# The first expert block begins before the token table is made, beside the last batch's routing

## The chip, the core and the metric

The kernel runs on one core of one Trainium2 chip. The metric is device time in microseconds, the median of three runs of one launch. A core has TensorE (PE, matrix products into eight PSUM banks), VectorE (DVE), ScalarE (ACT), GpSimd (POOL) and SyncE (SP); each has its own instruction stream, and they wait for one another by semaphores. Bulk transfers are issued from SP, ACT and POOL queues and carried by 16 DMA engines.

## The reference

Eight batches of 512 tokens with 256 features go through an AdaLN block: linear attention without softmax (32 heads of 8), a group norm over each head, a projection, a residual; then a mixture of experts.

```python
h = _layernorm(x) * (1 + ca) + sa
x = x + ga * attention(h)                       # qkv, k^T v per head, group norm, out projection
h = _layernorm(x) * (1 + cb) + sb
logits = h @ gate_w.T                           # 4096 tokens, 8 experts
weights, selected = phi_routing(logits)         # two experts per token
for e in range(8):
    g = silu(h @ w1[e].T) * (h @ w3[e].T)       # 256 -> 1024
    out = out + wte[:, e:e + 1] * (g @ w2[e].T) # 1024 -> 256
x = x + gb * out
```

## The kernel before

**Two stages.** The attention stage is a software pipeline over the eight batches (0 to 7). A step `i` works on several of them: queries and keys of `i+1`, context of `i`, second norm and transposes of `i-1`, routing of `i-2`. The last steps, 7, 8 and 9, have nothing new to fetch, so they run the routing of batches 5, 6 and 7. Routing computes logits (PE, L456), the best two experts and the jitter masks (DVE), the rank of each token within its expert (PE, `ranks`, L511, which waits for `mk_r`), and then `routed` (DVE): row numbers (`slot`), weights, and the running fill level `base` of each expert's region. With the slots known, POOL scatters the batch's rows to `xg` in DRAM, eight indirect DMAs for each batch. Each expert has a region there, and `pad` fills 512 empty rows behind its last one.

**The expert stage.** For each expert it works through blocks of 512 rows, then tails of 128. A block is: `turn` (eight PE transposes of the loaded `rows` into banks 6 and 7), `turned` on ACT (`xhi`, the high part) and on DVE (`xlo`, the rest), `up` (96 products of 128x512 into banks 0 to 3, in three parts: high by high, low weights by high, high by low), silu on ACT, product on DVE, split into `hhi` and `hlo`, and `down` (96 products of 128x256 into banks 4 to 7). The outputs `ysb` are scattered with an add by POOL. The turn of the next rows stands between `up` and `down` of the present ones. `row_ld` counts row loads, `xh_r` and `xT_r` the two halves of `turned`.

**Weights.** An expert's weights come in eight chunks of 768 columns into `raw`; ACT makes the high part `whi`, DVE the low part `wlo` (`low_chunk` for expert 0, `prepare` later), and each `wlo` counts `wp_l`. Once `wlo` is made, the chunk of `raw` is free and is refilled for the next expert, by SP (`refill`) for expert 1 and by ACT from then on. Chunks 0 to 5 hold all of w1 and w3, chunks 5 to 7 w2.

**The table.** How many blocks and tails each expert has is known only when batch 7 has been routed. DVE makes a table of four words from `base` by 16 short dependent instructions (L1109 to L1128), and signals `tab_r`. Every engine loads the four words into registers (`experts`, L98) and computes from each the counts and the starting numbers of two experts. All engines do this before their first block.

**The order around the change.** SP: six refills of `raw`, then the flag `short` (L384, set when expert 0 has under 512 rows after batch 5; then the first load has to wait for all scatters), the wait for the scatters of batches 0 to 5, the load of the first 512 rows, the pad, two refills, the table. PE, at its end: ranks of batch 7, eight filler products (`keep_busy`, whose results nobody reads), a wait for `sl_r` (batch 7 routed), the turn, four fillers, the table, the first block. DVE: routing of batch 7, the table, low chunks 6 and 7, `xlo`. ACT: the second norm of batch 7 in step 7, ahead of its copies of batch 6's transposes.

Of the kernel before, what the change touches and what calls it, by code (L numbers as in the profile page):

```python
# [16 lines left out]
P = 128  # L17
# [18 lines left out]
WC = 3 * KH * F // NCH  # L36
EPS = 1e-5
# [3 lines left out]
def constants():  # L41
# [12 lines left out]
        "half": np.full((P, NJ), -0.5),  # L54
    }
# [35 lines left out]
def experts(eng, tab, expert):  # L91


    def blocks(v, full, tails):
        again = ((v >> 2) & 15).with_bounds(min_val=0, max_val=B * S // BLK - 1)
        return again, v & (NT - 1), full + tails, full * NT + tails

    v = [eng.value_load(tab[0:1, m:m + 1], min_val=0, max_val=32 * 32 * 4096 - 1) for m in range(E // 2)]  # L98
    for m in range(E // 2):
        full, tails = v[m] >> 17, (v[m] >> 12) & 31  # L100
        again, tail, g0, t0 = blocks(v[m], full, tails)
        expert(2 * m, 0, True, again, tail, g0, t0)
        expert(2 * m + 1, 1, m < E // 2 - 1, *blocks(v[m] >> 6, full + again + 1, tails + tail))


def adaln_moe_kernel(nc, x, modc_in, modb_in, attp, cst, we, out):
    _, CW = constants()
    ctx = ExitStack()
    with ctx:
# [211 lines left out]
        def _(sp):  # L321
# [58 lines left out]
            refill(0, NCH - 2)  # L380
# [5 lines left out]
            with sp.If(short < 1):  # L386
                load_rows(0, 0)
            sp.wait_ge(pad_r, 1)
# [7 lines left out]
            sp.wait_ge(tab_r, 1)  # L396

            def expert(e, half, more, again, tail, g0, t0):

                for s in scat_end:  # L400
                    sp.wait_ge(s, 128)
# [19 lines left out]
            experts(sp, tab, expert)  # L421
# [3 lines left out]
        def _(pe):  # L425
# [18 lines left out]
            def step(i, q):  # L444
# [116 lines left out]
                if cur and not nxt:  # L561
                    keep_busy(18)
                if prv:
# [20 lines left out]
            def expert(e, half, more, again, tail, g0, t0):  # L584
                hi, lo, full = whi[half], wlo[half], again + 1
                hold(pe, wp_l, (e + 1) * NCH)
# [66 lines left out]
                with pe.Fori(0, full) as k_:  # L653
                    g = g0 + k_
# [3 lines left out]
                    pe.wait_ge(y_r, t0 + k_ * NT + 1)  # L658
                    turn(g + 1)
                    for t in range(2):  # L660
# [4 lines left out]
                    for t in range(2, NT):  # L665
                        down(g, t, range(NF))
                with pe.If(tail > 0):
# [721 lines left out]
```

## Time and profile before

| | |
|---|---|
| median of 3 runs | 821.9 us (821.79 to 823.38) |
| profiled execution, its own time | 821.07 us |
| its span, first to last instruction | 819.3 us |
| TensorE busy | 784.2 us, 96% of the span |
| VectorE, ScalarE, GpSimd busy | 56%, 39%, 38% |
| mean granted TensorE clock | 0.981 |
| DMA over the span | 100 GB/s |

The page divides the span into 40 slices of 20.5 us. TensorE is busy for nine tenths or more of each slice but the first, the last, and the tenth and eleventh (184 to 225 us), where it is at seven tenths and the granted clock reads 0.7 and 0.6. That is where the attention stage ends and the expert stage begins. Start times in timelines and chains are microseconds from the start of the span. "<-" in brackets names what ended a wait. An "x96" is a group of 96 instructions merged into a row.

### The profile page before, as it was taken

The numbers are of one execution on the slowest core, as the hardware profiler recorded it, in microseconds if no ns is written. First come the engines' busy times: TensorE is split into PE (matmuls) and PEld (weight loads), VectorE is DVE, ScalarE is ACT, GpSimd is POOL, SyncE is SP. The second block draws the span as 40 slices with busy tenths as digits, with TensorE's granted clock in tenths as the row PEclk, the third lists the DMA queues.
The fourth block names the chain that finished last, engine by engine and source line by source line (L and its number), as shares of the span: only waits on it lengthen the run. The fifth ranks groups of instructions, "written<-read, shape, count | busy, mean of one in ns | idle before, by whom it ended". The sixth has DMA issues, their size and how long they took to land.

```text
span 819.3 us, 13504 instructions
## 1 busy us (share of the span) xinstructions
PE 784.2 (96%) x4478; PEld 669.9 (82%) x4478; DVE 458.3 (56%) x1100; ACT 323.6 (39%) x529; POOL 310.9 (38%) x318
## 2 busy tenths in 40 slices
PE   5999999997799999999999999999999999999995
PEld 3878878876589889898989889888989889897985
DVE  4767889877665546435643643464365446434341
ACT  3454455544154334414442532363253334423240
POOL 2222556556735052343225052504324062343323
PEclk9999999997699999999999999999999999999998
DMA  9501222223858146243713453355237132232212
GB/s 362 199 10 47 99 98 98 99 105 132 260 139 203 43 72 152 62 84 79 204 37 63 127 119 67 74 153 110 47 73 203 41 51 40 38 59 54 47 32 23
DMA packets 44669, 82.04 MB, mean 100 GB/s; under 512 B 5778, under 2 KB 28634, under 8 KB 44354
## 3 DMA queue, kind: packets, MB, share of 16 engines
q0 software_dynamic: 16576, 26.30, 16.8%
q1 hardware_dynamic: 21124, 36.20, 13.8%
q10 hardware_dynamic: 6912, 18.88, 7.9%
q8 instruction: 24, 0.39, 0.2%
q14 instruction: 33, 0.27, 0.1%
HBM read 55.64 MB, written 26.10 MB: 100 GB/s over the span
## 4 chain that ended last, share of the span: by engine, by line
PE 83%; DVE 7%; issue 3%; POOL 2%; ACT 1%; DMA 1%; DVEq 0%; SPq 0%; POOLq 0%; ACTq 0%
PE ps L597 44%; PE ps L609 21%; PE ps L496 4%; PE ps L581 2%; PE ps L633 2%; PE ps L549 2%; PE ps L486 1%; DVE st L863 1%; PE ps L468 1%; PE ps L456 1%; POOL xg L1252 1%; PE ps L541 1%; PE ps L648 1%; DVE X L1031 1%; DMA rows<-xg 1%
## 5 line engine op out<-in xcount | busy, mean ns | idle before, releaser
L1312 POOL DMA_INDIRECT out<-ysb,rowid x67 | 106.3, 1586 | 321.7 <-DVE ysb L1177 285.1
L597 PE MATMUL ps<-xhi,whi 128*128 128x512 f32 x512 | 160.9, 395 | 0.6 <-issue 0.6
L810 ACT ACTIVATE sg<-ps 128x512 f32<-128x512 f32 x128 | 76.6, 599 | 214.5 <-PE ps L597 214.5
L597 PE MATMUL ps<-xhi,wlo 128*128 128x512 f32 x512 | 161.1, 396 | 0.0
L597 PE MATMUL ps<-xlo,whi 128*128 128x512 f32 x512 | 160.7, 395 | 0.0
L1160 DVE TENSOR_TENSOR hf<-ps,sg 128x512 f32<-128x512 f32 x128 | 88.6, 692 | 123.0 <-ACT sg L810 123.0
L609 PE MATMUL ps<-whi,hhi 128*128 128x256 f32 x512 | 144.7, 283 | 0.0
L609 PE MATMUL ps<-wlo,hhi 128*128 128x256 f32 x512 | 143.6, 280 | 0.0
L609 PE MATMUL ps<-whi,hlo 128*128 128x256 f32 x512 | 143.4, 280 | 0.0
L1149 DVE TENSOR_TENSOR hlo<-hf,hhi 128x512 fp32r<-128x512 f32 x128 | 88.5, 691 | 69.9 <-ACT hhi L789 69.9
L597 PEld LDWEIGHTS ps<-xlo,whi 128*128 128x128 f32 x512 | 96.1, 188 | 23.6
L597 PEld LDWEIGHTS ps<-xhi,wlo 128*128 128x128 f32 x512 | 96.1, 188 | 23.3
L597 PEld LDWEIGHTS ps<-xhi,whi 128*128 128x128 f32 x512 | 95.0, 188 | 22.9 <-issue 1.1
L789 ACT ACTIVATE hhi<-hf 128x512 fp32r<-128x512 f32 x128 | 81.0, 633 | 76.5 <-DVE hf L1160 75.8
L609 PEld LDWEIGHTS ps<-whi,hlo 128*128 128x128 f32 x512 | 96.5, 188 | 0.0
L609 PEld LDWEIGHTS ps<-wlo,hhi 128*128 128x128 f32 x512 | 96.3, 188 | 0.0
L609 PEld LDWEIGHTS ps<-whi,hhi 128*128 128x128 f32 x512 | 96.3, 188 | 0.0
L1299 POOL DMA_INDIRECT gbr<-gbscr,meta x67 | 71.2, 1062 | 33.4 <-issue 19.3
L1177 DVE SCALAR_TENSOR_TENSOR ysb<-ps,meta,gbr 128x256 f32<-128x256 f32 x67 | 31.6, 482 | 82.1 <-PE ps L609 81.1
L1252 POOL DMA_INDIRECT xg<-h,slot x48 | 48.3, 1006 | 40.6 <-DVE h L997 27.0
L1004 DVE TENSOR_TENSOR wlo<-raw,whi 128x768 fp32r<-128x768 f32 x64 | 60.9, 955 | 1.2
L701 ACT ACTIVATE whi<-raw 128x768 fp32r<-128x768 f32 x64 | 52.3, 841 | 16.5 <-DVE wlo L1004 16.5
(190 smaller groups left out, 941.8 us busy)
## 6 DMA issues: line engine op xcount, KB each, us to landing
raw<-we ACTq DMA_DIRECT2D x48, 384.0 KB, 4.1
rows<-xg SPq DMA_DIRECT2D x20, 512.0 KB, 3.8
raw<-we SPq DMA_DIRECT2D x16, 384.0 KB, 5.9
xg<-padt SPq DMA_DIRECT2D x8, 532.0 KB, 7.2
out<-X SPq DMA_DIRECT2D x8, 512.0 KB, 4.4
modb<-modscr SPq DMA_DIRECT2D x8, 384.0 KB, 3.9
X<-x SPq DMA_DIRECT2D x1, 2560.0 KB, 18.4
X<-x SPq DMA_DIRECT2D x3, 512.0 KB, 11.6
```

Source lines behind the costliest of these rows:

```text
L496: mm = pe.matmul(ps[(0, 1, 4, 5)[j]][:, :], h_[:, k, j * P:(j + 1) * P], w[:, k, D:3 * D], start=(n == 0 and k == 0), stop=(n == 2 and k = ...
L597: mm = pe.matmul(ps[f % 2 * 2 + n_][:, :], a[:, at:at + P], b_[:, k, :], start=(k == 0 and a is hi and b_ is xhi), stop=(k == KH - 1 and b ...
L609: mm = pe.matmul(ps[4 + t][:, 0:D], a[:, f, t * P:(t + 1) * P], b_[:, at:at + D], start=(f == 0 and a is hhi and b_ is hi), stop=(f == NF ...
L701: act.activation(whi[dst][:, bass.ds(chunk * WC, WC)], raw[:, bass.ds(chunk * WC, WC)], ACT.Copy)\
L789: act.activation(hhi[:, f, :], hf[:, f % 2, :], ACT.Copy).then_inc(hi_r, 1)
L810: act.activation(sg[:, f % 2, :], ps[f % 2 * 2][:, :], ACT.Silu).then_inc(sg_r, 1)
L1004: return dve.tensor_tensor(wlo[dst][:, bass.ds(chunk * WC, WC)], raw[:, bass.ds(chunk * WC, WC)], whi[dst][:, bass.ds(chunk * WC, WC)].bit ...
L1149: dve.tensor_tensor(hlo[:, f, :], hf[:, f % 2, :], hhi[:, f, :].bitcast(F32), ALU.subtract)\
L1160: dve.tensor_tensor(hf[:, f % 2, :], ps[f % 2 * 2 + 1][:, :], sg[:, f % 2, :], ALU.mult)\
L1252: pool.indirect_dma_start(xg, bass.IndirectOffsetOnAxis(ap=slots(b, q)[:, n:n + 1], axis=0), routed_rows(b, q)[:, n % NJ, :], None)\
L1299: pool.indirect_dma_start(gbr[:, t, :], None, gbscr, bass.IndirectOffsetOnAxis(ap=meta[:, t, E + 1:E + 2].bitcast(I32), axis=0))\
L1312: pool.indirect_dma_start(out, bass.IndirectOffsetOnAxis(ap=rowid[:, t:t + 1], axis=0), ysb[:, t, :], None, bounds_check=B * S - 1, oob_is ...
```

## The change

The first block of each expert needs no table: every expert has at least one. The change writes that block out ahead of the counts, and has the engines ask for the counts behind it.

- `experts` hands each expert a function `counts()`. Its first call waits for `tab_r` and loads two words (they were four), in each of which four experts have 6 bits; starting numbers are summed up in registers. PE, ACT and DVE call it behind the first block, SP and POOL at an expert's start.
- DVE makes the table with 8 instructions in place of 16, behind `xlo` of the first rows and ahead of low chunks 6 and 7.
- SP loads the first rows behind two refills; refills 2 to 5 come behind that load.
- PE no longer waits for `sl_r` before the first turn; the half that goes to bank 7 waits for the second link of the last `routed`, which frees that bank. The first block needs six chunks of weights for `up`, and waits for all eight ahead of `down`.
- Fillers on PE: 10 new ones between logits 6 and the transposes of batch 7; 10 and 2 in place of 8 and 8 around the last ranks; 3 in place of 4 behind the turn.
- ACT does the second norm of batch 7 one step later, behind the copies of batch 6's transposes.

```diff
+UPC = -(-2 * KH * F // WC)
+        "place": np.tile(64.0 ** (np.arange(E) % 4), (P, 1)),
-def experts(eng, tab, expert):
...
-    v = [eng.value_load(tab[0:1, m:m + 1], min_val=0, max_val=32 * 32 * 4096 - 1) for m in range(E // 2)]
...
+def experts(eng, tab, tab_r, expert):
+    words, place = [], [0, 0]
+
+    def counts(e):
+        if not words:
+            eng.wait_ge(tab_r, 1)
+            for n in range(2):
+                words.append(eng.value_load(tab[0:1, n:n + 1], min_val=0, max_val=64 ** 4 - 1))
+        left = (words[e // 4] >> (6 * (e % 4))) & 63
+        again = (left >> 2).with_bounds(min_val=0, max_val=B * S // BLK - 1)
+        tail = left & (NT - 1)
+        if e < E - 1:
+            place[0] = eng.snap(place[0] + again + 1 + tail, min_val=1, max_val=64)
+            place[1] = eng.snap(place[1] + left + NT, min_val=NT, max_val=E * CAP // P)
+        return again, tail
+
+    for e in range(E):
+        expert(e, e % 2, e < E - 1, lambda: counts(e), *place)
...
@@ SP
-            refill(0, NCH - 2)
+            refill(0, 2)
...
                 load_rows(0, 0)
+            refill(2, NCH - 2)
...
-            sp.wait_ge(tab_r, 1)
@@ PE
-                    keep_busy(8)
+                    keep_busy(10)
                     ranks()
-                    keep_busy(8)
+                    keep_busy(2)
...
+                if prv and not cur:
+                    keep_busy(10)
                 if prv:
                     pe.wait_ge(h2_r, i)
...
                 for k in range(KH):
+                    if isinstance(g, int) and g == 0 and k:
+                        pe.wait_ge(rp_l, (B - 1) * 4 + 2)
...
-                hold(pe, wp_l, (e + 1) * NCH)
+                hold(pe, wp_l, (e + 1) * NCH if e else UPC)
...
+                    if first and not e:
+                        pe.wait_ge(wp_l, NCH)
...
+                block_(g0, t0, True)
+                again, tail = counts()
+                full = again + 1
+                with pe.If(again > 0):
+                    with pe.Fori(1, full) as k_:
+                        block_(g0 + k_, t0 + k_ * NT, False)
...
-            pe.wait_ge(sl_r, B)
             turn(0)
-            keep_busy(4)
-            pe.wait_ge(tab_r, 1)
+            keep_busy(3)
@@ ACT
                     high_chunks((1, 2))
-                    second_norm(B - 1, 1 - q)
+                if last and i == B:
+                    second_norm(B - 1, q)
...
-            act.wait_ge(sl_r, B)
@@ DVE
             turned(0)
 
+            tlink(dve.scalar_tensor_tensor(tabf[:, 1, :], base[:, :], float(P - 1), c("region"), ALU.add, ALU.subtract))
...
+            tlink(dve.tensor_reduce(tabf[:, 0, 0:2], tabf[:, 3, :].rearrange("p (n e) -> p n e", n=2), AX_X, ALU.add))
+            dve.tensor_copy(tab[:, 0:2], tabf[:, 0, 0:2]).then_inc(tab_r, 1)
+            for n in range(6, NCH):
+                low_chunk(n)
```

TensorE between the last logits and the first block, before (L442 are fillers, L511 the ranks, L581 the turn, L98 the table's words):

```order
L456 MATMUL ps<-A,hT 128x8 x7
L442 MATMUL ps<-hTh,wqh 128x512 x8
L511 MATMUL ps<-mk,trib 128x8 [waits mk_r]
L511 MATMUL ps<-mk,trib 128x8 x13
L442 MATMUL ps<-hTh,wqh 128x512 x8
L581 MATMUL ps<-C,rows 128x128 [waits row_ld,sl_r]
L581 MATMUL ps<-C,rows 128x128 x7
L442 MATMUL ps<-hTh,wqh 128x512 x4
L98 TENSOR_LOAD tab [waits tab_r]
L98 ISA x2
```

The same place now (L452 are fillers, L521 the ranks, L595 the turn, L611 products of the first block):

```order
L466 MATMUL ps<-A,hT 128x8 x7
L452 MATMUL ps<-hTh,wqh 128x512 x10
L521 MATMUL ps<-mk,trib 128x8 [waits mk_r]
L521 MATMUL ps<-mk,trib 128x8 x13
L452 MATMUL ps<-hTh,wqh 128x512 x2
L595 MATMUL ps<-C,rows 128x128 [waits row_ld]
L595 MATMUL ps<-C,rows 128x128 x3
L595 MATMUL ps<-C,rows 128x128 [waits rp_l]
L595 MATMUL ps<-C,rows 128x128 x3
L452 MATMUL ps<-hTh,wqh 128x512 x3
L611 MATMUL ps<-xhi,whi 128x512 [waits wp_l,hf_r,xh_r]
```

The table's loads have left this place; behind the turn stand three fillers and then the block.

SyncE from the refills of `raw` to the first pad, before:

```order
L305 DMA raw<-we 128x768 [waits wp_l] x6
L384 TENSOR_LOAD tab [waits short_r]
L384 ISA x2
L386 COMPARE_AND_BRANCH [waits scat]
L377 DMA rows<-xg 128x4x256 [waits tp_ps]
L386 UNCONDITIONAL_BRANCH
L313 TENSOR_LOAD tab [waits pad_r]
```

The same place now:

```order
L314 DMA raw<-we 128x768 [waits wp_l] x2
L393 TENSOR_LOAD tab [waits short_r]
L393 ISA x2
L395 COMPARE_AND_BRANCH [waits scat]
L386 DMA rows<-xg 128x4x256 [waits tp_ps]
L395 UNCONDITIONAL_BRANCH
L314 DMA raw<-we 128x768 [waits wp_l] x4
L322 TENSOR_LOAD tab [waits pad_r]
```

Four of the six refills have moved behind the load of the first rows.

TensorE at the end of expert 0's first block, now (L623 is `down`, L611 `up` of the second block, L686 and L687 the If and the loop):

```order
L623 MATMUL ps<-wlo,hhi 128x256
L102 TENSOR_LOAD tab [waits tab_r]
L102 ISA x2
L102 TENSOR_LOAD tab
L102 ISA x2
L686 REGISTER_ALU x2
L686 COMPARE_AND_BRANCH
L687 UNCONDITIONAL_BRANCH
L687 ISA
L604 ISA [waits xh_r]
L611 MATMUL ps<-xhi,whi 128x512 [waits hf_r]
```

Two loads of the table, a compare-and-branch and the loop's entry stand between the two blocks.

## Rows read from the trace of the kernel before

**Rows 1.** Chain that ended last, 212 to 257 us: start, us, what.

```profile
212.29 5.75 DMA rows<-xg
...
218.18 1.94 PE ps L581 x8
...
221.69 0.56 issue
222.25 22.66 PE ps L597 x96
244.91 0.87 PE ps L581 x8
245.78 11.40 PE ps L609 x96
```

**Rows 2.** Timeline of GpSimd: start, us, engine line op [idle before].

```profile
201.55 0.99 POOL L1252 DMA_INDIRECT xg<-h,slot  x1 [0.30 <-issue]
205.45 1.75 POOL L1252 DMA_INDIRECT xg<-h_mid,slot_last  x1 [2.91 <-DVE h_mid L997]
...
226.54 0.96 POOL L1252 DMA_INDIRECT xg<-kv,slot_last  x1 [0.31 <-issue]
229.69 0.84 POOL L1292 DMA_DIRECT2D meta<-xg  x1 [2.18 <-DMA xg<-kv,slot_last]
```

**Rows 3.** Landing times: rows (L377, 200 to 300), then raw (180 to 260).

```profile
DMA to landing us min/median/max: 3.7/5.3/5.7
...
DMA to landing us min/median/max: 3.2/4.3/8.3
```

**Rows 4.** Timeline of VectorE: logits of batch 6, end of routing, table, xlo.

```profile
198.76 0.19 DVE L941 COPY lg<-ps 128x32 f32<-128x32 f32 x1 [2.17 <-PE ps L456]
...
211.58 0.15 DVE L989 TENSOR_TENSOR base<-base,ps 128x8 f32<-128x8 f32 x1
...
212.61 0.36 DVE L1108 CAST tab<-base 128x8 int32<-128x8 f32 x1
...
215.99 1.82 DVE L1004 TENSOR_TENSOR wlo<-raw,whi 128x768 fp32r<-128x768 f32 x2
221.43 1.29 DVE L1140 TENSOR_TENSOR xlo<-ps,xhi 128x512 fp32r<-128x512 f32 x2 [3.63 <-ACT xhi L778]
```

**Rows 5.** Timeline of TensorE, logits, fillers and transposes.

```profile
172.99 1.85 PE L456 MATMUL ps<-A,hT 128*128 128x8 f32 x16
...
190.73 1.09 PE L567 MATMUL ps<-C,h_mid 128*128 128x128 f32 x8 [1.97 <-DVE h_mid L1026]
195.17 3.55 PE L456 MATMUL ps<-A,hT 128*128 128x8 f32 x16 [3.35 <-ACT hT L764]
...
205.88 3.76 PE L442 MATMUL ps<-hTh,wqh 128*128 128x512 f32 x8
```

**Rows 6.** Timeline of ScalarE.

```profile
191.99 2.07 ACT L687 ACTIVATE kv<-X,nm,rs 128x256 f32<-128x256 f32 x4 [7.00 <-POOL nm L1238]
...
228.64 0.84 ACT L701 ACTIVATE whi<-raw 128x768 fp32r<-128x768 f32 x1
```

**Rows 7.** Windows: us, engines busy, PEclk, DMA share, GB/s.

```profile
196.60:202.00 5.40, 5.40 (x22) 4.71 (x22) 3.07 (x26) 2.04 (x5) 4.18 (x5) 0.50 0.32 114
218.10:221.40 3.30, 3.22 (x12) 2.76 (x12) 0.00 (x0) 1.08 (x2) 2.46 (x3) 0.50 1.13 233
```

**Rows 8.** Timeline of SyncE's queue.

```profile
231.28 15.00 SPq L377 DMA_DIRECT2D rows<-xg  x2
```

**Rows 9.** TensorE's sequencer: table loads; a block's end (branch, wait registers).

```profile
L98 PEldq TENSOR_LOAD <-tab x4: 306/455/520, 218.2 to 220.6; - x4
...
L653 PEldq FUSED_REGOPS  x2: 66/81/96, 254.9 to 255.5; - x2
...
L653 PEldq COMPARE_BRANCH  x1: 246/246/246, 255.2 to 255.2; - x1
...
L590 PEldq ALU_OP  x1: 36/36/36, 256.3 to 256.3; - x1
```

More of the change, by code:

```diff
@@ L395, in _, with expert @@
             refill(NCH - 2, NCH)
-            sp.wait_ge(tab_r, 1)
-            def expert(e, half, more, again, tail, g0, t0):
+            def expert(e, half, more, counts, g0, t0):
+                again, tail = counts()
                 for s in scat_end:
@@ L419, in expert @@
                     hold(sp, add_st, (t0 + full * NT + tail) * 16)
-            experts(sp, tab, expert)
+            experts(sp, tab, tab_r, expert)
         @block.tensor
@@ L582, in turn, with expert @@
                 mm.then_inc(tp_ps, 1)
-            def expert(e, half, more, again, tail, g0, t0):
-                hi, lo, full = whi[half], wlo[half], again + 1
-                hold(pe, wp_l, (e + 1) * NCH)
+            def expert(e, half, more, counts, g0, t0):
+                hi, lo = whi[half], wlo[half]
+                hold(pe, wp_l, (e + 1) * NCH if e else UPC)
                 def up(g, f):
@@ L651, in tail_block, with block_ @@
                     mm.then_inc(y_ps, 1)
-                with pe.Fori(0, full) as k_:
-                    g = g0 + k_
+                def block_(g, t0, first):
                     pe.wait_ge(xh_r, g + 1)
@@ L781, in _, with expert @@
             turned(0)
-            act.wait_ge(tab_r, 1)
             act.wait_ge(x1_st, 16 * B)
-            def expert(e, half, more, again, tail, g0, t0):
+            def expert(e, half, more, counts, g0, t0):
                 def high(g, f):
@@ L845, in expert @@
                         tail_block(g0 + full + k)
-            experts(act, tab, expert)
+            experts(act, tab, tab_r, expert)
         @block.vector
@@ L1143, in _, with expert @@
             turned(0)
-            def expert(e, half, more, again, tail, g0, t0):
+            tlink(dve.scalar_tensor_tensor(tabf[:, 1, :], base[:, :], float(P - 1), c("region"), ALU.add, ALU.subtract))
+            tlink(dve.tensor_copy(tabi[:, :], tabf[:, 1, :]))
+            tlink(dve.tensor_scalar(tab[:, 0:E], tabi[:, :], P.bit_length() - 1, None, ALU.logical_shift_right))
+            tlink(dve.tensor_copy(tabf[:, 2, :], tab[:, 0:E]))
+            tlink(dve.tensor_scalar(tabf[:, 2, :], tabf[:, 2, :], float(NT), float(-NT), ALU.max, ALU.add))
+            tlink(dve.tensor_tensor(tabf[:, 3, :], tabf[:, 2, :], c("place"), ALU.mult))
+            tlink(dve.tensor_reduce(tabf[:, 0, 0:2], tabf[:, 3, :].rearrange("p (n e) -> p n e", n=2), AX_X, ALU.add))
+            dve.tensor_copy(tab[:, 0:2], tabf[:, 0, 0:2]).then_inc(tab_r, 1)
+            for n in range(6, NCH):
+                low_chunk(n)
+            def expert(e, half, more, counts, g0, t0):
                 def low(g, f):
@@ L1205, in expert @@
                         tail_block(g0 + full + k, t0 + full * NT + k)
-            experts(dve, tab, expert)
+            experts(dve, tab, tab_r, expert)
         @block.gpsimd
@@ L1321, in _, with expert @@
             gates(0, NT)
-            def expert(e, half, more, again, tail, g0, t0):
+            def expert(e, half, more, counts, g0, t0):
+                again, tail = counts()
                 at = e * CAP
@@ L1340, in expert @@
                     finish(g, n, NT, after, NT)
-            experts(pool, tab, expert)
+            experts(pool, tab, tab_r, expert)
 _ORDER = ["x", "wmc", "wmb", "attp", "cst", "we"]
```

40 lines of the change are left out of this document (7 added, 33 removed).

## The prediction

> **What bounds the kernel now.** I read the chain of waits first, then each engine's timeline around the place that the change touches, then the granted clock, then the sequencer's own instructions.
>
> The chain from 212 us to the end of the first expert block is in [rows 1]. From 222.25 on it is TensorE alone: 22.66 us of gate and value products, the turn of the next rows at 244.91, 11.40 us of down products, and so on, block after block, to the last. Nothing on this chain waits for another engine for long. So whatever moves the first product (222.25), and is not lost again before TensorE's work is continuous, moves the end by as much. Ahead of it the chain is a pile of waits: SyncE loads the first 512 rows only at 212.29, after six weight refills, the load takes 5.75 us, the turn comes at 218.18, then four idle-filling products to 221.69, then 0.56 us of "issue". The reader should see that TensorE does next to nothing useful between 210 and 222.
>
> **How early can the first block start.** Four conditions, each with its own time.
>
> The rows. After the change the load stands behind two refills and the wait for batch 5's scatter. GpSimd issues the last of those scatters at 201.55 [rows 2]. How long such a wait takes is seen at the end of the same queue: issue of the last scatter at 226.54, meta load released at 229.69, so 3.1 us. That gives 204.7, and about 0.3 us for branch and issue: 205.0. A row load lands 3.7 to 5.7 us after issue [rows 3]. Rows are there at 208.7 to 210.7.
>
> The banks. The second half of the turn waits for the second link of the last batch's routing, the update of base, at 211.58 in before [rows 4]. This time depends on routing, which the change also moves. ScalarE now copies batch 6's transposes before it normalises batch 7. In before logits of batch 6 waited 3.35 us for that copy and began at 195.17, although the transposes ran at 190.73, 1.1 us long [rows 5]; the cause is that ScalarE was waiting for and then doing kv, 191.99 to 194.06 [rows 6]. VectorE's two instructions on kv took it to 196.6 (198.76 less the 2.17 us that it then waited for the logits [rows 4]), 2.5 us after kv. Now logits begin near 192.5, kv ends 0.4 us later, those two instructions near 197.0, and VectorE takes the logits up at 197.1 instead of 198.76: 1.7 us earlier. If TensorE keeps up, the same 13 us of VectorE work (198.76 to 211.58+0.15) then ends at 210.0.
>
> Whether TensorE keeps up hangs on its clock. In before the granted clock is 0.50 (1.2 GHz) from 196.6 to 202 [rows 7], after TensorE stood nearly idle from 191.8 to 195.2; the logits then cost 3.55 us instead of 1.85 [rows 5]. The change adds 10 filler products between the logits and batch 7's transposes. Eight took 3.76 us at half clock [rows 5], so ten take 4.7 there and 2.4 at full clock. At full clock they end before the rows of batch 7 are there and cost nothing. At half clock they hold up transposes and ranks: ranks of batch 6 would be done near 203.8 where VectorE wants them at 200.9, and the base update slips to 212.9. With no clock row for the new order I keep both ends, 210.0 and 212.9, and take 210.3, nearer the early end, because the idle stretch that preceded the fall shrinks from 3.35 us to about 0.7.
>
> The copies. From the end of the turn to the first product: in before the turn ends at 220.12 (218.18 + 1.94 [rows 1]) and VectorE's xlo begins, once ScalarE's copy is done, at 221.43 [rows 4], 1.3 us later. So turn finished 210.9 to 211.2, first product at 212.5. VectorE's xlo is wanted by the fifth product, 0.9 us in, and comes 1.2 us in: 0.3 us stall.
>
> The table. Its 16 small VectorE instructions, between 212.7 and 216.0 in before [rows 4], so 0.2 us each, no longer stand ahead of xlo; eight remain, behind it. The six weight chunks that `up` needs are made ahead of the last `routed`, so they are no condition of their own.
>
> First product: 222.25 - 212.5 = 9.75 us earlier. Its range is 212.1 to 215.1.
>
> **What is given back inside the first block.**
>
> Weights for expert 1. Refills 6 and 7 follow low chunks 6 and 7, which now follow the table: xlo ends 213.8, eight instructions take 1.6 us, two chunks 1.8 [rows 4], so the last refill is issued near 217.6. It lands 3.2 to 8.3 us later [rows 3], taken 4.1: 221.7. ScalarE wants all eight chunks 6.4 us after the first product (228.64 - 222.25 [rows 6]), at 218.9. It stalls 2.8 us, and behind it in its queue stand hhi and the next silu, for which VectorE's hf and TensorE's fifth group wait. A group is 22.66 / 8 = 2.8 us, so TensorE wants its fifth at 212.5 + 0.3 + 11.2 = 224.0. Between ScalarE's resuming and that group stand whi (0.84), hhi, silu and VectorE's hlo and hf, an estimated 3.1 us by the 0.6 to 0.8 us that such instructions take: 224.8, 0.8 us lost. Ends: 0 and 3 us.
>
> The clock. TensorE will be idle about 3 us while VectorE routes the last batch (fillers end near 205, mk comes near 208), and only two fillers, the turn and three more follow. In before a similar idle stretch was followed by half clock from 218.1 to 221.4 [rows 7] and it was four fillers and the turn that bore it. Now products of the block may bear it. A stretch at half clock loses half its length; I take 2 us of it, 1.0 us lost, with ends 0 and 1.7.
>
> So TensorE would reach the turn of the second rows at 212.5 + 22.66 + 0.3 + 0.8 + 1.0 = 237.3.
>
> The second rows. SyncE loads them only when all scatters have landed: scatters at 229.7 [rows 2], then the pad, then the rows at 231.28 [rows 8], landing 5.7 later [rows 3], 237.0. Nobody waited for it, since the turn came at 244.91. The scatter chain is GpSimd's own, 16 scatters back to back, the first at 205.45 on batch 6's slots, the last at 226.54 [rows 2]. It moves with routing: 1.75 us earlier at best, 1.2 later at half clock. So the rows land between 235.3 and 238.2. **This is the new wait**: it is late together with TensorE's own 237.3, and it caps the gain however early the first product is. I take the turn at 237.1, which is 7.8 us before 244.91.
>
> The table's words at the block's end. TensorE's four loads took from 218.2 to 221.5 [rows 9], 0.83 us each; two make 1.7. Its sequencer reaches the end of a block at 254.9 and has done its branch registers at 256.3, while the next product starts at 257.18. So it has 2.3 us of lead and uses 1.4. With 1.7 more and a second branch (0.25 us by the compare-and-branch row) it would need 3.3: 1.0 us idle, once. The low end is 0, the high end 1.9 if nothing covers. I take 1.0. The lead of 2.3 us, at 11.40 / 96 = 0.12 us per down product [rows 1], is some 20 products.
>
> By the Trainium skill (page "TensorE: Matmul & The Clock Gate", its opening table) TensorE's queue holds 64 instructions. With a weight load per product that would be 32 products, 3.8 us by the spacing above, and the loads would be hidden: the sum would be 1.0 better. The trace shows a shorter lead, and the trace decides.
>
> The other experts. Each now has its first block written out, one If and one loop entry more, and a few register sums. The same lead covers them, 0 us; the high end is 8 times 0.25, 2 us. The Trainium skill speaks against it (page "Runtime: NRT & Kernel Launch", section "Instruction fetch mechanics"): a taken branch to a far target breaks the sequential prefetch and stalls. The taken branch back over a whole block at 255.2 cost 246 ns here [rows 9] and no product was late for it, so by this row there is nothing to add, and with two blocks per expert the new loop takes fewer of them.
>
> **The sum.** 7.8 - 1.0 = 6.8 us, against the profiled execution: 821.07 - 6.8 = 814.3. The median of the three runs stands 0.8 above that execution, so 815.1.
>
> **Rivals.**
>
> *Second rows and routing late together.* Half clock from 192 on holds the ranks up, the scatters start 1.2 us later, row load and pad collide with ScalarE's refills for expert 2, which follow the first block and so come some 9 us earlier, and the turn waits until 239 or 240. For it: the clock was 0.50 throughout routing. Against: less idle before it. Gain 3.5 to 5: 817.7. Chance 0.20.
>
> *Nothing given back.* Clock full, refill lands early, the lead covers the two loads: 9.7 us at the first product, capped at 9.6 by rows at 235.3: 812.3. Chance 0.12.
>
> *The start hardly moves.* If the first load's wait on scatters or the first turn is held until the last batch's rows are written (226.5), little is left, about 2 us: 820. The load at 212.29 in before already ran ahead of them, so the short path is taken. Chance 0.04, half of it within 0.2%.
>
> *Slower.* The first block's products run at 1.2 GHz, since the fillers that stood ahead of them are gone: price, half of the time spent there. The gain of 6.8 us turns at about 14 us more at half clock, counted from the first product; over the whole 34.9 us it would be 17 lost, and 825 or more. For it: clock 0.50 for some 20 us of routing though TensorE was busy. Against: the clock rose at 221.4 after 3.2 us of dense 128- and 512-column work [rows 7], and the block is nothing but that. Chance 0.04.
>
> The forecast itself holds 0.60, with its own range 813 to 817. Range over all: 811.5 to 819. A difference under 0.2% (1.6 us) can't be told from none here. Faster by more than that: 0.60 + 0.20 + 0.12 + 0.02 = 0.94; within it 0.02; slower 0.04.
>
> **What would show it.** Row load issued near 205 on SyncE; first product at 212 to 213; logits of batch 6 near 192.5; ScalarE waiting for raw near 219; TensorE waiting for rows near 236; an idle of about 1 us after the first block's last down product; later blocks as long as before. Wrong if the clock reads 0.50 past 218, if idle time appears at every expert's second block, or if the gathers for the first outputs come after 243.

## The result, and the profile after

Before: median 821.85 us (821.57 to 823.38, 4 runs). After: median 816.65 us (816.11 to 816.96, 4 runs). The ratio is 0.9931, 95% interval 0.9917 to 0.9945: the change saves 0.55 to 0.83%, 4.5 to 6.8 us. The forecast was a gain of 6.8 us and a time of 815.1; the medians differ by 5.2 us, and the time lies 1.6 us above the forecast and inside its range. The profiled executions stand closer together: 821.07 and 816.89, spans 819.3 and 815.2, 4.1 us apart. A part of what is missing lies upstream of the change: batch 6's transposes start at 191.40, 0.67 us later than in the trace before [rows 5]. Experiment 1, whose TensorE program is the one before, has them at 191.47, so this is no effect of the change.

TensorE around the start of the first block, after. Columns as in [rows 5]: start and length in us, line, output and inputs, shapes, count, and in brackets the idle time and who ended it.

```profile
191.40 1.09 PE L579 MATMUL ps<-C,h_mid 128*128 128x128 f32 x8 [1.98 <-DVE h_mid L1045]
193.33 2.94 PE L466 MATMUL ps<-A,hT 128*128 128x8 f32 x16 [0.83 <-ACT hT L785]
196.12 4.61 PE L452 MATMUL ps<-hTh,wqh 128*128 128x512 f32 x10
...
210.46 0.51 PE L521 MATMUL ps<-mk,trib 128*128 128x8 bf16 x14 [3.28 <-DVE mk L993]
210.82 0.98 PE L452 MATMUL ps<-hTh,wqh 128*128 128x512 f32 x2
211.60 1.91 PE L595 MATMUL ps<-C,rows 128*128 128x128 f32 x8
213.16 1.55 PE L452 MATMUL ps<-hTh,wqh 128*128 128x512 f32 x3
214.69 0.74 PE L611 MATMUL ps<-xhi,whi 128*128 128x512 f32 x2
...
216.08 0.73 PE L611 MATMUL ps<-xlo,whi 128*128 128x512 f32 x2 [0.18 <-DVE xlo L1134]
...
227.56 0.73 PE L611 MATMUL ps<-xhi,whi 128*128 128x512 f32 x2 [0.95 <-DVE hf L1165]
...
240.61 1.07 PE L595 MATMUL ps<-C,rows 128*128 128x128 f32 x8 [1.59 <-DMA rows<-xg]
```

The fillers' length tells the clock: the first ten take 4.61 us, the ten at 204.64 take 2.54. The first product comes at 214.69, 7.6 us earlier than the 222.25 of [rows 1]. The second turn comes at 240.61 in place of 244.91, 4.3 earlier: of 7.6 us gained, 3.3 are given back inside one block. The idle times in brackets name 0.18 (`xlo`), 0.95 (`hf`, the product of gate and value that VectorE makes from two of the block's banks, which frees them) and 1.59 (the second rows) of them; the last 0.5 are taken up below.

The chain of waits over the same stretch (start us, us, what):

```profile
205.83 1.75 POOL xg L1258
...
227.44 4.25 DMA xg<-kv,slot_last
...
232.50 0.59 SPq L323
...
233.77 6.71 DMA rows<-xg
...
240.61 1.07 PE ps L595 x8
241.68 11.40 PE ps L623 x96
253.08 22.54 PE ps L611 x96
```

The chain has left TensorE. It runs along GpSimd's 16 scatters (most of them 1.27 us apart, four 1.8 to 2.1), the landing of the last, the pad of expert 1 (L323) and the load of the second rows, and meets TensorE at 240.61. From there on it is the chain of [rows 1], 4.1 us earlier: 253.08 in place of 257.18.

The other engines in this stretch, after: ScalarE, VectorE, then SyncE's queue.

```profile
192.10 1.08 ACT L785 ACTIVATE hT<-ps 128x512 f32<-128x512 f32 x2 [6.43 <-PE ps L579]
193.07 2.07 ACT L707 ACTIVATE kv<-X,nm,rs 128x256 f32<-128x256 f32 x4
...
224.46 0.85 ACT L721 ACTIVATE whi<-raw 128x768 fp32r<-128x768 f32 x1 [2.81 <-DMA raw<-we]
```

```profile
203.13 0.22 DVE L1001 TENSOR_TENSOR eu<-ex,un 128x64 f32<-128x64 f32 x1 [1.82 <-PE ps L521]
...
211.95 0.15 DVE L1008 TENSOR_TENSOR base<-base,ps 128x8 f32<-128x8 f32 x1
```

```profile
206.06 0.38 SPq L386 DMA_DIRECT2D rows<-xg  x1
...
218.63 1.19 SPq L314 DMA_DIRECT2D raw<-we  x2
232.50 0.59 SPq L323 DMA_DIRECT2D xg<-padt  x1
233.77 8.41 SPq L386 DMA_DIRECT2D rows<-xg  x2
```

ScalarE's copies now stand ahead of kv. VectorE waits 1.82 us for the ranks, behind the new fillers. SyncE issues the row load at 206.06 (before 212.29) and the last refills at 218.63; ScalarE wants them at 221.65 and gets them at 224.46.

The granted clock (columns as in [rows 7]):

```profile
194.10:197.50 3.40, 3.40 (x14) 3.15 (x14) 2.30 (x2) 1.03 (x3) 2.52 (x3) 0.50 0.44 159
197.50:200.90 3.40, 3.40 (x11) 2.57 (x10) 3.23 (x27) 0.00 (x0) 2.76 (x3) 0.51 0.35 120
200.90:204.30 3.40, 3.40 (x39) 3.04 (x38) 1.51 (x11) 2.98 (x6) 2.05 (x3) 1.00 0.64 171
...
211.20:214.60 3.40, 3.40 (x13) 2.57 (x11) 2.00 (x15) 1.26 (x4) 2.79 (x3) 0.52 1.04 410
214.60:218.00 3.40, 3.22 (x13) 2.28 (x13) 3.02 (x11) 0.03 (x1) 2.48 (x4) 1.00 0.94 303
```

Half clock, 1.2 GHz, from 194 to 201 and again from 211 to 214.6, the second time behind the 3.28 us idle. It is the turn and the fillers that bear it; the block begins with the clock's return to 2.4 GHz.

TensorE's sequencer between the first block's last down product and the next product (duration in ns, first and last start):

```profile
L102 PEldq TENSOR_LOAD <-tab x2: 313/403/493, 250.8 to 251.7; - x2
...
L686 PEldq COMPARE_BRANCH  x1: 72/72/72, 252.5 to 252.5; - x1
...
L687 PEldq FUSED_REGOPS  x1: 46/46/46, 252.8 to 252.8; - x1
```

The next product follows at 253.08 in the chain and no idle time stands before it. The table's two words were forecast to cost 1.0 us here; they cost none.

### The profile page after: what moved, and what is told of

It is laid out like the page before. It is cut to its first block, busy times and chain, and to the rows that moved or that the text cites. A ratio compares the mean times of both kernels' runs of the same rounds, so it can differ in the third digit from the quotient of the medians.

```text
span 815.2 us, 13340 instructions
## 1 busy us (share of the span) xinstructions
PE 782.2 (96%) x4483; PEld 667.1 (82%) x4483; DVE 456.6 (56%) x1093; ACT 323.5 (40%) x529; POOL 310.8 (38%) x318
## 4 chain that ended last, share of the span: by engine, by line
PE 80%; DVE 7%; POOL 4%; issue 4%; DMA 1%; ACT 1%; DVEq 0%; SPq 0%; ACTq 0%; POOLq 0%
PE ps L611 41%; PE ps L623 22%; PE ps L506 4%; POOL xg L1258 3%; PE ps L595 2%; PE ps L647 2%; PE ps L559 2%; PE ps L496 1%; DVE st L882 1%; PE ps L478 1%; PE ps L551 1%; DMA rows<-xg 1%; PE ps L466 1%; PE ps L662 1%; DVE X L1050 1%
## 5 line engine op out<-in xcount | busy, mean ns | idle before, releaser
L611 PE MATMUL ps<-xhi,whi 128*128 128x512 f32 x512 | 161.0, 395 | 0.9 <-DVE hf L1165 0.9
L611 PE MATMUL ps<-xlo,whi 128*128 128x512 f32 x512 | 160.9, 395 | 0.2 <-DVE xlo L1134 0.2
L611 PE MATMUL ps<-xhi,wlo 128*128 128x512 f32 x512 | 161.0, 395 | 0.0
L623 PE MATMUL ps<-whi,hhi 128*128 128x256 f32 x512 | 144.7, 283 | 0.0
L623 PE MATMUL ps<-wlo,hhi 128*128 128x256 f32 x512 | 143.5, 280 | 0.0
L623 PE MATMUL ps<-whi,hlo 128*128 128x256 f32 x512 | 143.5, 280 | 0.0
L611 PEld LDWEIGHTS ps<-xlo,whi 128*128 128x128 f32 x512 | 96.0, 188 | 24.1 <-DVE xlo L1134 0.6
L611 PEld LDWEIGHTS ps<-xhi,wlo 128*128 128x128 f32 x512 | 96.1, 188 | 23.2
L611 PEld LDWEIGHTS ps<-xhi,whi 128*128 128x128 f32 x512 | 94.9, 188 | 23.9 <-DVE hf L1165 1.4
L623 PEld LDWEIGHTS ps<-whi,hlo 128*128 128x128 f32 x512 | 96.5, 188 | 0.0
L623 PEld LDWEIGHTS ps<-whi,hhi 128*128 128x128 f32 x512 | 96.4, 188 | 0.0
L623 PEld LDWEIGHTS ps<-wlo,hhi 128*128 128x128 f32 x512 | 96.2, 188 | 0.0
```

Of the source, the lines that this page charges most:

```text
L611: mm = pe.matmul(ps[f % 2 * 2 + n_][:, :], a[:, at:at + P], b_[:, k, :], start=(k == 0 and a is hi and b_ is xhi), stop=(k == KH - 1 and b ...
L623: mm = pe.matmul(ps[4 + t][:, 0:D], a[:, f, t * P:(t + 1) * P], b_[:, at:at + D], start=(f == 0 and a is hhi and b_ is hi), stop=(f == NF ...
```

## The experiments

Each is the kernel before or the changed one with the lines shown changed. Times are medians with lowest and highest; the ratio is to the kernel before on the same chip.

**1. The early row load alone, in the kernel before.**

```diff
-            refill(0, NCH - 2)
+            refill(0, 2)
...
                 load_rows(0, 0)
+            refill(2, NCH - 2)
```

> The kernel before with one part of the change: the first rows are loaded behind two refills of raw, all else as before. Theory (the start was late for two reasons one behind the other, row load and table): rows are there at about 210 and the turn waits for the last routing (212.7), so it runs at 212.8 to 214.7; then the table's four loads, which end about 3.5 us after tab_r (216.1) and leave the first product at 220.2 to 220.6 instead of 222.25. The end comes 1.5 to 2 us earlier: 820.1. The turn of the second rows still finds them waiting (237 against 243). Rival (the row load alone made the start late, the table was covered): first product at 216, end 5 us earlier, 817. Rival (half clock eats it): the fillers behind the turn are too few, products begin at half clock, no gain: 821.9.

Measured 821.88 us (820.73 to 822.74, 10 runs), ratio 0.9998 (0.9989 to 1.0008). TensorE's timeline in it:

```profile
214.78 1.41 PE L582 MATMUL ps<-C,rows 128*128 128x128 f32 x8
215.95 1.17 PE L443 MATMUL ps<-hTh,wqh 128*128 128x512 f32 x4
221.83 0.78 PE L598 MATMUL ps<-xhi,whi 128*128 128x512 f32 x2 [4.71 <-issue]
```

The turn comes 3.4 us earlier, and the first product still at 221.83: 4.71 us of "issue" are the wait for the table and its four loads, which TensorE's sequencer goes through from 216.8 to 220.9. After that idle stretch the clock is down again at the start of the block:

```profile
222.00:226.00 4.00, 4.00 (x11) 3.17 (x12) 0.00 (x0) 0.00 (x0) 2.88 (x4) 0.57 0.52 197
```

It averages 0.57 from 222 to 226, and the block takes 24.21 us for 22.66. The early rows alone bring nothing: the product gains 0.4 us, and the block loses 1.55 by the clock.

**2. The change without the early row load.**

```diff
-            refill(0, 2)
+            refill(0, NCH - 2)
...
-            refill(2, NCH - 2)
```

> The changed kernel with the first row load back behind six refills. Theory (the second rows cap the gain at a turn at 240.6): rows are issued near 212.9, land near 218.6, first product near 221.2, turn of the second rows wanted at 221.2 + 22.7 + 0.3 = 244.2, later than the cap, so the end is 3.6 us later than in the changed kernel: 820.2. Rival (the gain comes from the table, the early load does nothing): 816.6, no change.

Measured 822.22 us (820.23 to 824.32, 10 runs), ratio 1.0003 (0.9992 to 1.0015). Its row on TensorE:

```profile
218.38 1.97 PE L594 MATMUL ps<-C,rows 128*128 128x128 f32 x8 [6.31 <-DMA rows<-xg]
```

The load is issued at 212.66, the turn waits 6.31 us for it, the first product comes at 221.52, and the block behind takes 23.73 us. So all the rest of the change, the table's absence with it, brings nothing either. Rows and table were two conditions side by side, each of which alone holds the first product at 221.5 to 222; only both together free it, and the gain can't be divided between them. A part of each zero is the clock: in both experiments TensorE stood idle for long just before the block and began it at half clock, and in the changed kernel it began at full.

**3. The second rows without their wait.** Expert 0's second block reads rows 0 to 511, loaded ahead of the wait for the scatters.

```diff
+                if not e:
+                    with sp.If(again > 0):
+                        with sp.Fori(1, full) as k:
+                            load_rows(0, g0 + k)
                 for s in scat_end:
                     sp.wait_ge(s, 128)
...
-                with sp.If(again > 0):
...
+                if e:
+                    with sp.If(again > 0):
```

It leaves out the wait for the rows that this block should read, so its output is wrong, and it serves to price the wait alone.

> The changed kernel, but expert 0's second block takes the first 512 rows again, which are complete, and SyncE issues that load ahead of the wait for the last scatters; the output is not the reference's. It takes the cap away. Theory (TensorE stood 1.59 us at the second turn for its rows alone, and had reached it at 239.02): turn at 239.0, end 1.6 us earlier than the changed kernel, 815.0; what then comes late are the gathers for the first outputs (VectorE stood 5.8 us for them without TensorE noticing). Rival (the gathers take the place of the rows as the bound, since VectorE's first output was at 250.75 and TensorE's next use of those banks or of ysb's room follows): no gain, 816.6.

Measured 815.08 us (814.97 to 816.24, 4 runs), ratio 0.9920 (0.9903 to 0.9937), as expected. The second turn begins at 238.57 without idle time. Against the changed kernel's nine runs (its first four and those of experiment 10) the mean is 1.6 us lower, give or take 1.0; by the two ratios alone, 0.9920 and 0.9931, it would be 0.9. Below the wait for rows lies the next bound, not at the 237.3 of the forecast but at 238.6, and it isn't TensorE's work by itself. The chain here runs over weights: the last refill for expert 1 lands, ScalarE makes `whi`, VectorE `wlo`, `hlo` and `hf`, and the product that waits for `hf` is followed by 11.47 us of products up to the turn.

```profile
226.44 0.61 DVE hf L1170
227.06 0.04 issue
227.10 11.47 PE ps L616 x48
238.57 0.87 PE ps L600 x8
```

**4. The pad behind the row loads.**

```diff
-                if more:
-                    pad(sp, e + 1)
                 full = again + 1
                 with sp.If(again > 0):
                     with sp.Fori(1, full) as k:
                         load_rows(e * CAP + k * BLK, g0 + k)
+                if more:
+                    pad(sp, e + 1)
```

> The changed kernel with each expert's pad of the next region issued behind the load of its own second rows instead of ahead of it. Theory (the second rows landed at 240.5 because 532 KB of padding stand ahead of them in the same queue, 1.3 us of issue and 5.9 us of landing): the load is issued 1.2 us earlier and is alone, lands by 237 to 238, the turn runs when TensorE reaches it, 239.0: 815.0, as with free rows. Rival (the load is slowed by ScalarE's refills and the DMA engines' load as a whole, not by the pad): only the 1.2 us of issue, turn at 239.4, 815.4. Rival (the pads, now behind a load that waits for TensorE's turn, hold up each next expert's first rows): slower by a microsecond or more per expert, above 820.

Measured 815.81 us (814.75 to 817.07, 4 runs), ratio 0.9929 (0.9911 to 0.9948). In the profiled execution, 814.78, the last scatter starts at 227.51, as late as in the changed kernel (227.44). The rows go out at 231.77, 2.0 us earlier, and land 3.9 us later where they took 6.7. The turn waits for nothing:

```profile
238.49 0.87 PE ps L595 x8
```

The wait goes, as the theory said. That the pad ahead is what made the load slow is not shown by this alone: in experiments 8 and 12 the load stands ahead of the pad too and takes 6.3 and 5.7 us. The four times lie in two groups (814.8 and 817), too far apart to show a gain; 11 takes it up again.

**5. The change without the ten new fillers.**

```diff
-                if prv and not cur:
-                    keep_busy(10)
```

> The changed kernel without the 10 new fillers between the logits of batch 6 and the transposes of batch 7. Theory (in the changed kernel they ran at half clock, 4.6 us, and VectorE then stood 1.82 us for the ranks of batch 6, which shifts routing, the scatter chain and with it the second rows): ranks wait only for mk, routed of batch 6 starts 1.7 us earlier, the first scatter of batch 6 near 204.1 instead of 205.83, first product near 213 instead of 214.7, second turn near 239, end 1.7 us earlier: 814.9. Rival (the fillers are what lifts the clock at 200.9, without them the first block starts at 1.2 GHz and loses 1.7 us or more): 816.6 or later, granted clock 0.50 past 218. Rival (fillers without effect, since VectorE is the bound there): 816.6.

Measured 816.17 us (815.92 to 816.68, 4 runs), ratio 0.9911 (0.9887 to 0.9936). VectorE's wait for the ranks shrinks from 1.82 to 0.60, the last 16 scatters start 1.23 us earlier (204.60), the first product 1.5 earlier (213.19). But the wait for `hf` in the block grows from 0.95 to 1.48, and the turn waits again:

```profile
239.55 1.06 PE L593 MATMUL ps<-C,rows 128*128 128x128 f32 x8 [1.49 <-DMA rows<-xg]
```

The fillers do cost what the forecast feared, on the ranks; of the 1.5 us at the first product the second turn keeps 1.1, and between the times (816.17 and 816.65) no gain is clear of chance.

**6. Low chunks 6 and 7 ahead of the table.** The two lines `for n in range(6, NCH): low_chunk(n)` move ahead of the table's first instruction.

> The changed kernel with low chunks 6 and 7 made ahead of the table instead of behind it, so refills 6 and 7 are issued 1.6 us earlier. Theory: ScalarE's wait for the weights of expert 1 (2.81 us, it ended 224.4) shrinks by 1.6 us and TensorE's stall of 0.95 at 227.56 goes; the end stays, since the turn of the second rows waits for the rows anyway (1.59 us there becomes 2.5): 816.6. Rival (that stall is on the path): 815.7. Rival (the later table delays the counts on SyncE and GpSimd): 817 or later.

Measured 817.08 us (816.12 to 818.26, 4 runs), ratio 0.9921 (0.9894 to 0.9948). ScalarE's wait for raw is 1.81 for 2.81, the wait for `hf` is gone, and the turn still comes at 240.84, waiting 1.16 for its rows. No time is gained, as forecast, but the traced execution shows the reason only in part: in it the logits begin 1.0 us later (194.34), the first scatter 1.4 and the first product 1.6 (216.33), so the refills go out at 218.63 as before, and the wait at the turn is shorter and not longer.

**7. The second norm of batch 7 at its old place.**

```diff
                     high_chunks((1, 2))
-                if last and i == B:
-                    second_norm(B - 1, q)
+                    second_norm(B - 1, 1 - q)
```

> The changed kernel with the second norm of batch 7 back in step 7, ahead of ScalarE's copies of batch 6's transposes. Theory (the earlier logits were paid back by the half-clock fillers: routed of batch 6 started at 203.13 against 202.75 in the kernel before, so the move brought no time): logits of batch 6 begin at 195.9 again, and the 10 fillers now stand behind them at half clock, 199.5 to 203.8: the transposes of batch 7 come at 203.8 and the ranks of batch 6 near 206: 3 us late, and all behind it: 819.5. Without half clock it would be 818. Rival (the move does nothing, the fillers do nothing): 816.6.

Measured 820.21 us (819.30 to 821.71, 10 runs), ratio 0.9969 (0.9956 to 0.9981). TensorE in it:

```profile
196.11 3.56 PE L466 MATMUL ps<-A,hT 128*128 128x8 f32 x16 [3.35 <-ACT hT L784]
...
243.80 1.07 PE L595 MATMUL ps<-C,rows 128*128 128x128 f32 x8 [1.66 <-DMA rows<-xg]
```

The logits wait 3.35 us again, as in [rows 5]; the fillers end at 204.1, VectorE waits 3.03 for the ranks, and all that follows is some 3.2 to 3.4 us later. This move on ScalarE, one line of the change, carries 3.1 us (by the ratios) to 3.6 (by the medians) of the 5.2 as long as the fillers stand where they do.

**8. Pad behind the row loads, and no new fillers (4 and 5 together).**

> The changed kernel with each pad behind its expert's row loads and without the 10 new fillers. Theory (second rows cap the gain, and their issue follows the scatter chain, which the fillers hold up by about 1.2 us): rows issued near 231.5 and landing 4 to 5.5 us later, so TensorE no longer waits for them but for its own work, 1.5 us of it the wait for hf behind ScalarE's raw: turn near 238.0 against 240.6, end 2.4 us earlier than the changed kernel: 814.2, and 1 us better than the pad alone. Rival (no addition: both attack the same wait): 815.5.

Measured 815.03 us (814.83 to 816.36, 5 runs), ratio 0.9921 (0.9907 to 0.9934). Rows go out at 228.89, land 6.3 us later, and the turn comes at 238.57 and waits for nothing. The first product is 0.8 us earlier than in experiment 3 (213.74 for 214.57) and the turn is at the same 238.57: the chain runs over the last refill here too, and the wait for `hf` is 1.29.

**9. The same, with low chunks 6 and 7 ahead of the table (4, 5 and 6 together).**

> The same with low chunks 6 and 7 ahead of the table as well. Theory (with the rows early, TensorE's stall behind ScalarE's wait for raw is now on the path, while it was hidden by the wait for rows before): the last refill is issued 1.6 us earlier, the stall of 1.5 us goes, turn near 236.7: 812.9. Rival (the rows are late again at 236.7 and cap it): 813.7. Rival (as alone, where it brought nothing: 817.1): 814.2, as without it.

Measured 816.20 us (814.75 to 816.98, 5 runs), ratio 0.9921 (0.9908 to 0.9935); expected was 812.9, and it was wrong: none of the five runs is under 814.7. The last two refills are issued from 215.18 on (217.63 in experiment 8), and ScalarE gets its weights no earlier:

```profile
224.62 0.84 ACT L719 ACTIVATE whi<-raw 128x768 fp32r<-128x768 f32 x1 [4.71 <-DMA raw<-we]
```

TensorE loses 2.83 us behind it. From the first of the two refills to ScalarE's start it is 9.4 us, where it was 5.8 in the changed kernel (218.63 to 224.46). The DMA engines' share of busy time is 1.13 from 214 to 218, where it was 0.96. The earlier issue comes nearer to the pad of expert 0 (213.12) and the other four refills; that these are what slows it is argued and not tested. The execution traced is the slowest of the five (816.98), so the trace may show more of this loss than the others had.

**10 to 12. The changed kernel, 4 and 8 side by side on one chip.**

> The changed kernel itself, on the same chip as the next two, as their yardstick. Expected 816.7, with the second turn waiting 1 to 1.6 us for its rows. If the 1.6 us between it and the best version so far is chance, this run and the next two agree within 0.5 us.

> Each expert's pad behind its row loads, beside the changed kernel on the same chip. Theory (the pad ahead of the second rows is part of what caps the gain): TensorE's own 239.0 decides, 1.2 to 1.6 us under the changed kernel, 815.3. Rival (the last scatters cap it, the pad is hidden): within 0.3 us of it.

> Pad behind the row loads, and none of the ten new fillers, beside both others on the same chip. Theory (two caps, both lifted): 1.6 to 2 us under the changed kernel, 815.0. Rival (once the pad is away, fillers make no difference): as the kernel with the pad behind.

Measured: changed kernel 816.91 us (815.73 to 818.72, 5 runs), ratio 0.9942 (0.9928 to 0.9955); pad behind 816.18 (814.85 to 817.30, 5 runs), ratio 0.9926 (0.9912 to 0.9939); pad behind and no fillers 815.42 (813.89 to 816.32, 4 runs), ratio 0.9914 (0.9899 to 0.9929). With the earlier runs each of the three has nine; their means are 816.93, 816.00 and 815.34. With the spread within one (0.8 to 1.05 us standard deviation) the first step, 0.9 us (-0.1 to 2.0), isn't clear of chance, and the whole, 1.6 us (0.7 to 2.5), is. The version without fillers and with the pad behind has the lowest mean of the kernels with a right output.

Experiment 11's trace is the nearest to a test of the pad by itself: its last scatter starts at 227.44, as in the changed kernel's first execution, and lands as late.

```profile
232.40 0.41 SPq L386 DMA_DIRECT2D rows<-xg  x1
239.03 0.87 PE ps L595 x8
```

The rows go out at 232.40 for 233.77, land 3.8 us later, at 236.2 for 240.5, and the turn at 239.03 waits for nothing. In none of the five traces with the pad behind (4, 8, 9, 11, 12) does the turn wait for rows. Of those with the pad ahead and an early first product it waits 1.2 to 1.7 us in four (the changed kernel, 5, 6, 7), and in one it doesn't, which comes next.

The profiled execution of the changed kernel in this set, 815.73 us, told something more. TensorE in it:

```profile
214.72 0.73 PE L611 MATMUL ps<-xhi,whi 128*128 128x512 f32 x2 [0.45 <-ACT xhi L797]
...
227.66 0.73 PE L611 MATMUL ps<-xhi,whi 128*128 128x512 f32 x2 [1.03 <-DVE hf L1165]
...
238.97 1.03 PE L595 MATMUL ps<-C,rows 128*128 128x128 f32 x8
```

and SyncE's queue:

```profile
230.68 0.58 SPq L323 DMA_DIRECT2D xg<-padt  x1
231.95 8.56 SPq L386 DMA_DIRECT2D rows<-xg  x2
```

The same program, and this time the turn waits for no rows. They go out at 231.95, 1.8 us earlier than in the execution above, since GpSimd's last scatter starts 1.0 earlier (226.43) and, by the time of the pad, lands 0.8 us sooner after it; they then take 5.8 us and are there at 237.7. TensorE is ready at 239.0 in both, and here the chain before it is the one of experiment 3, over the last refill. The second block then starts 1.56 us earlier (251.52 for 253.08), and 1.1 of them are left in the span (814.1 for 815.2): the lead is 1.43 at the last turn (791.94 for 793.37), and the last 0.3 go behind GpSimd's last output scatter, which starts 1.43 earlier as well. So the two paths are nearly level, and the wait is 0 or 1.6 us from one execution to the next.

## Why the prediction was right, and where it was not

**What bounds it, and the four conditions: right.** The first product had to wait for rows, banks, copies and table, and moved by 7.6 us once all were taken away. Experiments 1 and 2 show what the sum by itself couldn't: rows or table alone are worth nothing.

**First product, 212.5 forecast, 214.69 measured, inside its range.** The mis-sized term is the end of routing: base at 211.95 where 210.3 was taken, between 210.0 (full clock) and 212.9 (half). The reason to go near the early end, that the idle stretch ahead of the logits shrinks to about 0.7, was right in its number (0.83) and wrong in its conclusion: the clock was at half from 194 to 201 all the same. Fillers and logits took 4.61 and 2.94 us, the ranks were 1.82 us late (experiment 5: 0.60 without the fillers). These 1.65 us carry over in full, and the rest, 0.5, is the turn, at half clock too (1.91 us long).

**Inside the block.** xlo's stall 0.18 (forecast 0.3), ScalarE's wait for raw 2.81 (2.8), TensorE's loss by it 0.95 (0.8): all three near, from the order of the instructions and landing times alone. The exact 2.8 is partly luck: ScalarE wanted the weights 7.0 us after the first product and not 6.4, and got them after 9.8 and not 9.2, two terms each 0.6 too small; the forecast's own terms also give 217.2 for the last refill's issue, and not its 217.6. The 1.0 us for half clock didn't come; the turn and the fillers bore it. 239.02 less 214.69 less both stalls is 23.2 us, 0.5 more than the 22.66 of [rows 1]. Most of it lies in the first six products, 1.96 us long with 0.18 of idle time where six took 1.40 later on, and in the first two behind the wait for `hf`; why they are slower isn't shown. TensorE is ready at 239.0, where 237.3 was forecast: the 2.2 us of the first product less 0.5 here.

**The second rows: right as a mechanism, mis-sized.** 237.1 forecast, 240.48 measured, the largest error. The last scatter started at 227.44 and not 226.54 (0.9). From its start to the pad's issue it took 5.06 us and not 3.24 (1.8), and that is the landing: 4.25 us now and, by the start of SyncE's next step at 229.1, some 2.5 before. From the pad to the rows' issue it took 1.27 for 1.50 (0.2 less), and the load took 6.71 where 5.7 was the longest seen (1.0): together 3.5. This is most of the rival "second rows and routing late together": half clock on the first logits and fillers, ranks late, the turn past 240, a gain of 4.3 there where it said 3.5 to 5. Its sizes are others: the first of the 16 scatters starts 0.4 us later than before [rows 2] and not 1.2, and the larger part is the landing of the last scatter and of the rows, which the forecast took from the quieter stretch before. What slows them stays open. The rival names ScalarE's refills for expert 2, and the first of them does go out at 227.62 now, 0.2 us behind the start of the last scatter, and went out at 233.83 before. But in experiment 2 it went out at 230.74, only as the last scatter landed, and that scatter (226.44) took 4.3 us all the same. The forecast took the other case for the likelier. Experiment 3 prices the wait at about 1.6 us, and experiment 10 shows an execution without it. So what stays in both executions of the changed kernel is the 1.9 us that TensorE is late for the forecast turn (239.0 for 237.1), and the rows add 0 to 1.6.

**The table's words at the block's end: wrong, in the kernel's favour.** The lead was as forecast: the sequencer comes to the loads at 250.8 and the next product starts at 253.08, 2.3 us. The use was mis-sized: loads to 252.3, branches and the loop's entry to some 252.9, 2.1 in all instead of 3.3. The loads took 1.5 us for 1.7, and a first block has no loop to close, whose 246 ns branch and other registers [rows 9] had been counted. It fits with 0.2 us to spare. By the Trainium skill ("TensorE: Matmul & The Clock Gate", its opening table) the queue of 64 instructions would be the 3.8 us of lead estimated in the prediction, with the loads begun near 249.3. The row has them at 250.8, so again nearer 20 products than 32.

**The other experts: right, within 0.3 us.** The second blocks begin without idle time. The lead over the kernel before is 4.1 us at 253.08 and 3.8 at the last turn (793.37 for 797.17), and the spans differ by 4.1 again.

The time came out near because two errors cancel in part: 3.5 us too much gain at the second turn, 1.0 too little at the block's end. Of the difference 2.6 us show between the profiled executions (816.89 for 814.3) and 1.6 between the medians. That last microsecond is luck: the forecast added 0.8 us because the median before stood that far above its profiled execution, and now the median stands 0.2 below. The number lies in the forecast's own range (813 to 817); the mechanism is nearer to that of the rival at 817.7, whose gain of 3.5 to 5 us holds the 4.2 between the profiled executions.

## What to carry to other kernels

When several conditions hold a start, work out each one's own time and expect nothing from lifting one: here two parts worth nothing each (experiments 1 and 2) made 5 us together, and a third, one line on another engine, carried 3 of them (experiment 7). Then price the next meeting point with the landing times of a loaded stretch, not of a quiet one, and look at what stands in the queue between the last producer and that load (a 532 KB pad here). Behind that wait stands the next one: here the weights of the next expert, with the turn at 238.6 whether the first product came at 213.7 or at 214.6. Where two paths arrive within a microsecond of each other, one profiled execution doesn't tell which of them bounds the kernel.

## What the runs showed of the hardware that had not been expected

- TensorE at 1.2 GHz though busy without a gap: from 194.10 to 200.90 it is busy 6.8 of 6.8 us with logits (128x8) and ten fillers, at 0.50 and 0.51. It had been idle for 1.98 and 0.83 us at 191 and 193. Full clock returned at 201. Fillers meant for such a stretch delayed the work behind them (experiment 5).
- Half clock can come at no cost, where it fills an idle stretch. The ten fillers ahead of the last ranks took 2.54 us in the changed kernel, TensorE then stood 3.28 us, and the turn behind ran at half clock, 1.91 us. In experiment 5 they ran at half clock, 4.61 us, the idle time was gone, and the turn took 1.09. Of the four traces without the ten new fillers two went each way (5 and 9; 8 and 12), and the first product came at 213.19 and 212.95, and at 213.74 and 214.06.
- A load's landing time varies by over half with what else is under way: the second rows, 512 KB, took 5.2 to 6.7 us behind a pad of 532 KB (eight traces), and ahead of it 3.9 and 3.8 (4 and 11), but also 4.4, 6.3 and 5.7 where they went out 3 us earlier (9, 8 and 12). Two weight refills of 384 KB each took 5.8 us together when begun at 218.63, and 9.4 when begun at 215.18.
- The last of 16 indirect scatters, the same instruction in the same order, landed 2.4 to 2.7 us after its issue in experiments 1, 8, 9 and 12, and 3.4 to 4.3 in the changed kernel's two traces and in 2 to 7 and 11.
- Reading one word by TensorE's sequencer from on-chip memory took 313 to 493 ns, and two with their checks 1.5 us, hidden behind the down products of the block.
